# Expert tiles of 256 rows become pairs of 128-row tiles of two experts, with biases in the last weight row

**Profile.** How to read it: one execution, slowest core, us unless ns; L and a number is a source line. 1 busy time by engine, 2 the same in 40 slices (tenths; PEclk the granted TensorE clock), 3 DMA queues, 4 the chain that set the end, 5 groups by cost and what they waited for, 6 DMA issues and landing times.

```text
span 888.0 us, 19486 instructions
## 1 busy us (share of the span) xinstructions
PE 704.0 (79%) x4422; PEld 596.0 (67%) x4422; DVE 672.8 (76%) x1859; ACT 471.6 (53%) x1340; POOL 659.1 (74%) x516
## 2 busy tenths in 40 slices
PE   0425463005999999789999997999999999999996
PEld 0314342004888888678888886788888888888885
DVE  5789999002898887669888875788888888888884
ACT  2658786204899998879899898111112121111110
POOL 0277777777777776788888888888888888888860
PEclk9999999999999999989999999899999999999997
DMA  9722365824777877679898988333334433334330
GB/s 255 290 96 105 119 218 211 299 92 144 230 244 242 245 238 231 196 175 214 201 214 201 206 202 185 37 52 60 62 64 80 69 59 62 61 60 62 62 53 24
DMA packets 132227, 131.49 MB, mean 148 GB/s; under 512 B 16736, under 2 KB 121568, under 8 KB 132064
## 3 DMA queue, kind: packets, MB, share of 16 engines
q1 hardware_dynamic: 83040, 93.33, 35.2%
q0 software_dynamic: 49152, 37.78, 22.2%
HBM read 64.66 MB, written 66.39 MB: 148 GB/s over the span
## 4 chain that ended last, share of the span: by engine, by line
PE 42%; POOL 28%; issue 13%; DMA 7%; ACT 5%; SPq 3%; DVE 2%; ACTq 1%; DVEq 0%; POOLq 0%
POOL expert_rows L397 28%; PE bank L747 7%; PE ob L772 6%; PE bank L750 6%; DMA xin<-expert_rows 5%; PE kvb L720 3%; PE bank L736 3%; PE bank L730 2%; PE kvb L802 2%; PE ob L759 2%; PE kvb L674 2%; PE kvb L804 2%; PE bank L713 2%; PE bank L677 1%; PE ob L684 1%
## 5 line engine op out<-in xcount | busy, mean ns | idle before, releaser
L415 POOL DMA_INDIRECT xres<-expert_out,gidx x256 | 404.9, 1582 | 80.3 <-issue 77.5
L397 POOL DMA_INDIRECT expert_rows<-xr,sidx x256 | 254.0, 992 | 119.9 <-issue 81.4
L1064 DVE TENSOR_SCALAR glu<-kvb,wslot 128x256 f32<-128x256 f32 x192 | 92.7, 483 | 118.3 <-PE kvb L674 62.1
L667 PE MATMUL bank<-cst,xin 128*128 128x128 f32 x384 | 78.5, 288 | 68.2 <-DMA xin<-expert_rows 66.9
L522 ACT ACTIVATE yo<-ob,xin 128x128 f32<-128x128 f32 x384 | 125.1, 394 | 5.1 <-PE ob L684 2.8
L674 PE MATMUL kvb<-xT,wslot 128*128 128x256 f32 x384 | 118.2, 390 | 5.4 <-issue 4.8
L684 PEld LDWEIGHTS ob<-wslot,hid 128*128 128x128 f32 x768 | 111.9, 191 | 15.4 <-DVE hid L1077 4.5
L510 ACT ACTIVATE xT<-bank 128x256 f32<-128x256 f32 x192 | 80.0, 416 | 73.5 <-PE bank L667 65.9
L684 PE MATMUL ob<-wslot,hid 128*128 128x128 f32 x768 | 117.4, 276 | 0.5 <-DVE hid L1077 0.5
L677 PE MATMUL bank<-xT,wslot 128*128 128x256 f32 x384 | 115.6, 383 | 0.0
L504 ACT ACTIVATE wslot<-W 128x386 f32 x192 | 107.1, 559 | 1.0 <-ACT W L496 1.0
(11 more groups left out here) (151 smaller groups left out, 1291.7 us busy)
## 6 DMA issues: line engine op xcount, KB each, us to landing
xin<-expert_rows SPq DMA_DIRECT2D x192, 160.0 KB
expert_out<-yo SPq DMA_DIRECT2D x192, 128.0 KB
expert_rows<-zeros SPq DMA_DIRECT2D x66, 160.0 KB, 2.2
W<-weights SPq DMA_DIRECT2D x1, 6176.0 KB, 19.4
spill<-xc SPq DMA_DIRECT2D x16, 320.0 KB, 2.2
expert_rows<-xr,sidx POOLq DMA_INDIRECT x256
xres<-expert_out,gidx POOLq DMA_INDIRECT x256
xc<-spill SPq DMA_DIRECT2D x16, 256.0 KB, 3.1
```

Of the source, the lines that this page charges most:

```text
L397: pool.indirect_dma_start(out=xs[g][:, :], out_offset=bass.IndirectOffsetOnAxis(ap=sidx[:, n:n + 1], axis=0), in_=row(s * TPS + t, 0, ROW) ...
L415: pool.indirect_dma_start(out=xres[:, (s * TPS + t) * E:(s * TPS + t + 1) * E], out_offset=None, in_=yd[g][:, :], in_offset=bass.IndirectO ...
L667: m = pe.transpose(XTB[q % 2][:, i * P:(i + 1) * P], xin[q][:, i * ROW:i * ROW + E], ident)
L1064: TS(glu[u][:], GLB[u][:, 0:FT], wslot[q % BUFS][:, WROW - 2:WROW - 1], LIMIT, ALU.add, ALU.min).then_inc(glu_ready, 1)
```

**Starting point.**

| what | us |
|---|---|
| median of three runs | 888.81 |
| the profiled execution | 890.01, span 888.0 |
| busy PE / DVE / ACT / POOL | 704.0 / 672.8 / 471.6 / 659.1 |
| routing, VectorE and ScalarE busy | about 0 to 155 |
| tiles of group 0 | 211 to 372 |
| tiles of group 1 | 382 to 548 |
| attention | 548 to 888, PE busy 325.7 |
| 256 scatters (L397), mean of one | 0.992, 254.0 in all |
| 256 gathers (L415), mean of one | 1.582, 404.9 in all |
| DVE, 128x512 from PSUM (L1152), mean | 0.685 |
| DVE, hidden product 128x256 (L1077), mean | 0.418 |
| ACT, weight copy 128x386 (L504), mean | 0.559 |

**Computes.**

```python
# x: (16, 512, 128), f32
xn = layernorm(x)                                # mean and variance over the last axis
out = x + linear_attention(xn) + (xn + moe(xn))
# linear_attention: 16 heads of 8, elu(q)+1, elu(k)+1, chunked causal sum, num / den, W_out
# moe, per token, E = 32 experts, K = 4, H = F = 128:
t = rmsnorm(xn) * norm_scale
g = t @ gate_w.T + gate_b
vals, idx = top_k(g, 4); w = softmax(vals); combine = scatter(w at idx)
h1 = einsum('th,efh->tef', t, w1) + b1
glu = minimum(h1[..., ::2], 7); lin = clip(h1[..., 1::2], -7, 7)
h = glu * sigmoid(1.702 * glu) * (lin + 1)
moe = einsum('tef,ehf->th', h * combine, w2) + combine @ b2
```

**Patch.** The tile is now 128 rows, and the loop takes two tiles at once, each with its own expert. The bound on the number of tiles gives 160 tiles, so 80 pairs, per group. Both halves of a pair's up projections (gate and linear) go to one PSUM bank and are clamped by one VectorE instruction. Weights are multiplied by the norm scale and centred by a matmul, the last row of each weight takes the bias (through a small DRAM table), and the last column of each token row is 1. Of the four weight copies of two pairs, VectorE takes the first half of each pair and every other second half, ScalarE the remaining one. The places of all tokens (`gidx`) are computed between the routing and the tile loop.

```diff
-FT = 256
-SUB = FT // P
+FT = P
-PART = 8
+PART = 32
-NT = -(-((CAP * TOPK + NE * (FT - 1)) // FT) // BODY) * BODY
-TILES = GROUPS * NT
-WROW = 2 * FF + E + 2
+NT = -(-((CAP * TOPK + NE * (FT - 1)) // FT) // (2 * BODY)) * BODY
+PAIRS = GROUPS * NT
+WROW = 2 * FF + E
...
 # sync, start
                              x_d[:, i * part * TPS:(i + 1) * part * TPS, :]).then_inc(x_loaded[i], 16)
+            sp.dma_start(b1s[:], b1).then_inc(b1_loaded, 16)
             sp.wait_ge(fills_ready, 1)
...
+            sp.wait_ge(bias_ready, 1)
+            sp.dma_start(b1_row, b1s[:]).then_inc(b1_kept, 16)
...
-                sp.dma_start(xin[q][:], xs[g][ds(rows[q], FT), :].rearrange("(p s) e -> p (s e)", p=P)
-                             ).then_inc(xs_loaded[q], 16)
+                for h in range(2):
+                    sp.dma_start(xin[q][:, h * ROW:(h + 1) * ROW], xs[g][ds(rows[2 * q + h], FT), :]
+                                 ).then_inc(xs_loaded[q], 16)
...
+            sp.wait_ge(b1_kept, 16)
+            sp.wait_ge(w1_ready, NE // 2)
+            sp.dma_start(W3[P - 1:P, :, 0:2 * FF], b1_row.unsqueeze(0)).then_inc(b1_in, 16)
...
 # scalar
-            act.activation(w1, w1, ACT.Copy, scale=prm[:, P_NS:P_NS + 1]).then_inc(w1_ready, 1)
+            for k in range(NE // 2):
+                act.wait_ge(w1_done, k + 1)
+                act.activation(W3[:, 2 * k:2 * k + 2, 0:2 * FF], WB[k % 4].rearrange("p (n c) -> p n c", n=2),
+                               ACT.Copy).then_inc(w1_ready, 1)
...
-                    if not last or q < BODY - AHEAD:
-                        weights_in(n + (q + AHEAD), q + AHEAD, at[q + AHEAD])
+                    if q % 2 and (not last or q < BODY - AHEAD):
+                        weights_in(n + (q + AHEAD), q + AHEAD, at[q + AHEAD][1])
...
 # tensor
+            for k in range(NE // 2):
+                if k >= 4:
+                    pe.wait_ge(w1_ready, k - 3)
+                pe.matmul(WB[k % 4].rearrange("p (n c) -> p n c", n=2), centre[:], W3[:, 2 * k:2 * k + 2, 0:2 * FF],
+                          start=True, stop=True).then_inc(w1_done, 1)
...
-                pe.matmul(GLB[q % 2][:, 0:FT], wslot[q % BUFS][:, 0:FF], xT[q % BUFS][:],
-                          start=True, stop=True).then_inc(g_done, 1)
-                pe.wait_ge(lin_ready, since(n, 1))
-                pe.matmul(LNB[q % 2][:, 0:FT], wslot[q % BUFS][:, FF:2 * FF], xT[q % BUFS][:],
-                          start=True, stop=True).then_inc(l_done, 1)
+                for h in range(2):
+                    for c in range(2):
+                        m = pe.matmul(GLB[q % 2][:, (2 * c + h) * FT:(2 * c + h + 1) * FT],
+                                      wslot[q % BUFS][:, h * WROW + c * FF:h * WROW + (c + 1) * FF],
+                                      xT[q % BUFS][:, h * FT:(h + 1) * FT], start=True, stop=True)
+                m.then_inc(up_done, 1)
...
 # vector, start
             TS(gatew[:], prm[:, P_GATE:P_GATE + NE], prm[:, P_NS:P_NS + 1], None, ALU.mult).then_inc(consts_ready, 1)
             dve.sem_inc(rank_read, SLOTS)
+            dve.wait_ge(b1_loaded, 16)
+            TS(b1s[:, FF:], b1s[:, FF:], 1.0, None, ALU.add).then_inc(bias_ready, 1)
...
+            dve.wait_ge(rank_step, SEQS * 2)
+            for part in range(PARTS):
+                places(part)
...
+            def weights_in(n, q, es):
+
+                dve.wait_ge(y_done, since(n, BUFS - 1))
+                for h in range(1 if q % 2 else 2):
+                    m = dve.tensor_copy(wslot[q % BUFS][:, h * WROW:(h + 1) * WROW], W[:, ds(es[h] * WROW, WROW)])
+                m.then_inc(w_ready, 1)
...
-                TS(glu[u][:], GLB[u][:, 0:FT], wslot[q % BUFS][:, WROW - 2:WROW - 1], LIMIT, ALU.add, ALU.min
-                   ).then_inc(glu_ready, 1)
...
-                TS(lin[u][:], LNB[u][:, 0:FT], wslot[q % BUFS][:, WROW - 1:WROW], LIMIT + 1.0, ALU.add, ALU.min
-                   ).then_inc(lin_ready, 1)
+                TT(gate_lin[u][:, :, :], GLB[u].rearrange("p (c r) -> p c r", c=2),
+                   limit[:].unsqueeze(2).broadcast_to([P, 2, 2 * FT]), ALU.min).then_inc(up_ready, 1)
```

More of the change, by code:

```diff
@@ L62, with build @@
 P_ALL = P_NS + 1
-def build(nc, x, consts, params, gate_b, b2, weights, out):
+def build(nc, x, consts, params, gate_b, b2, b1, weights, out):
     ds = bass.ds
     xs = [nc.dram_tensor(f"expert_rows{g}", [(NE + 1) * SEG, ROW], F32).ap() for g in range(GROUPS)]
-    yd = [nc.dram_tensor(f"expert_out{g}", [NT * FT, E], F32).ap() for g in range(GROUPS)]
+    yd = [nc.dram_tensor(f"expert_out{g}", [NT * 2 * FT, E], F32).ap() for g in range(GROUPS)]
     spill = nc.dram_tensor("spill", [SEQS * P, SK], F32).ap()
+    b1_row = nc.dram_tensor("b1_row", [NE, 2 * FF], F32).ap()
     x_d = x.rearrange("b (t p) e -> p (b t) e", p=P)
@@ L132, in build @@
         ti = sb("ti", [P, 2, NE], I32)
-        tcol = sb("tcol", [P, 8])
+        past = sb("past", [P, 2, 2, NE])
+        tcol = sb("tcol", [P, 7, 2])
         padtab = sb("padtab", [1, GROUPS * NE], I32)
-        rowtab = sb("rowtab", [1, TILES], I32)
-        etab = sb("etab", [1, TILES + 2 * BODY], I32)
-        gsum = sb("gsum", [P, PART])
+        rowtab = sb("rowtab", [1, 2 * PAIRS], I32)
+        etab = sb("etab", [1, 2 * (PAIRS + 2 * BODY)], I32)
+        gsum = sb("gsum", [P, T * TOPK])
         ones_e = sb("ones_e", [P, NE])
[L140 to L147, removed]
+        xin = pair("xin", [P, 2 * ROW], n=BODY)
+        wslot = pair("wslot", [P, 2 * WROW], n=BUFS)
+        xT = pair("xT", [P, 2 * FT], n=BUFS)
+        gate_lin = pair("gate_lin", [P, 2, 2 * FT])
+        silu = pair("silu", [P, 2 * FT])
+        hid = pair("hid", [P, 2 * FT])
+        yo = pair("yo", [P, 2 * E], n=BUFS)
         rq, eq = xn
@@ L156, in build @@
         att = place[14].rearrange("p (t e) -> p t e", e=E)
[L157 to L160, removed]
+        rest = iter((TPS * OV, TPS * OV, 2 * TPS * H, BY_ROW * P, BY_ROW * E))
+        spot = 15 * L
+        spots = []
+        for width in rest:
+            spots.append(xr[:, spot:spot + width])
+            spot += width
+        vx = [v.rearrange("p (t c) -> p t c", c=OV) for v in spots[0:2]]
+        dn = spots[2].rearrange("p (i t h) -> p i t h", i=2, t=TPS)
+        qrow = spots[3]
+        num = spots[4].rearrange("p (t e) -> p t e", e=E)
         bank = [ctx.enter_context(nc.psum_tensor(f"bank{i}", [P, 512], F32)) for i in range(2)]
@@ L438, in row_tile @@
             def row_tile(s):
-                return lambda t: row(s * TPS + t, 0, E)
+                return lambda t: row(s * TPS + t, 0, E - 1)
             def res_tile(s):
@@ L466, in step @@
                 act.activation(xc[u][:, L:SK], CTB[u][:, 0:P], ACT.Copy).then_inc(ct_ready, 1)
+                if after:
+                    act.wait_ge(norm_done, s + 2)
+                    norm(res_tile(s + 1), s + 1, NB, ONER)
             act.sem_inc(xnT_ready, SLOTS)
@@ L519, in rows_out @@
+            def rows_out(n, q, es, stored):
                 act.wait_ge(y_done, n + 1)
                 act.wait_ge(y_stored[q % BUFS], stored)
-                for i in range(SUB):
-                    m = act.activation(yo[q % BUFS][:, i * E:(i + 1) * E], YB[q % 2][:, i * E:(i + 1) * E], ACT.Copy,
-                                       scale=xin[q][:, ds(e + (i * ROW + E), 1)])
+                for h in range(2):
+                    m = act.activation(yo[q % BUFS][:, h * E:(h + 1) * E], YB[q % 2][:, h * E:(h + 1) * E], ACT.Copy,
+                                       scale=xin[q][:, ds(es[h] + (h * ROW + E), 1)])
@@ L524, in rows_out, with experts @@
                 m.then_inc(y_ready, 1)
-            def experts(n, first, count):
-                at = table(etab[0:1, ds(n, first + count)], mybir.EngineType.Activation, NE - 1)
-                return {i - AHEAD: x for i, x in enumerate(at)}
+            def experts(n, count):
+                at = table(etab[0:1, ds(n * 2, 2 * count)], mybir.EngineType.Activation, NE - 1)
+                return {i - AHEAD: at[2 * i:2 * i + 2] for i in range(count)}
             def tiles(g, i, first=False, last=False):
@@ L548, in _ @@
             for g in range(GROUPS):
-                at = experts(g * NT, 0, 2 * AHEAD)
-                for q in range(AHEAD):
-                    weights_in(g * NT + q, q, at[q])
+                at = experts(g * NT, 2 * AHEAD)
+                weights_in(g * NT + 1, 1, at[1][1])
                 for q in range(AHEAD):
@@ L643, in tables @@
                 pe.wait_ge(tab_step, (g + 1) * TAB_STEPS)
-                pe.transpose(RB[0][0:1, P:2 * P], tcol[:, 6:7], ident)
-                pe.transpose(RB[0][0:1, 2 * P:3 * P], tcol[:, 7:8], ident).then_inc(tabT_done, 1)
+                for c in range(4):
+                    m = pe.transpose(RB[0][0:1, P + c * NT:P + (c + 1) * NT], tcol[0:NT, 5 + c // 2, c % 2:c % 2 + 1],
+                                     ident[0:NT, 0:NT])
+                m.then_inc(tabT_done, 1)
```

(77 more changed lines are left out.)

143 lines of the change are left out of this document (68 added, 75 removed).

**Outcome.** New time over old: 1.008, so slower.

The changed kernel takes 895.75 us (median of 4 runs, 894.24 to 896.7), the kernel before in the same comparison 887.89 us. The ratio is 1.008, with a 95% interval of 1.0041 to 1.0118: about 8 us slower. The forecast was 883 us in a range from 870 to 899, faster.

What follows compares the result with a forecast made beforehand. Tile loop and start gave 888 + 10.9 - 26 = 873 us, but GpSimd's gathers bound the end: 863 + 22.7 gives 885.6 us, less 2 or 3 for slighter contention; forecast 883 us, range 870 to 899.

Steps and rivals of the forecast that it cites:

- the wait for b1: At the start, VectorE waits for b1 queued behind all of x; the first scatter's start moves by about 10.9 us.
- the pair's time: In the second group's tile loop, 1.75 us per pair, so 80 pairs take 140 us, 26 us less.
- the strongest way to the other side: In the tile loop, halved row transfers or VectorE stretch a pair to 2.1 us, ending near 900 us; slower overall 0.15.
- the halved transfers: In the tile loop, halved row transfers were one of two possible causes of a pair taking 2.1 us.
- The gathers were the right wall: At the end, sequence 14's last gather lands near 863 us, ending the kernel at 885.6 us and swallowing most of the gain.
- The room for the extra work: Before the tile loop, placing and centring were to fit into the idle stretch from 155 to 211 us.
- the scatters of the second group: Between the groups, they gate the second group's tiles, so GpSimd's chain also sets when the last tiles start.
- 2.3 us that GpSimd waited ahead of its first gather: Before the gathers, GpSimd gets back 2.3 us of waiting at 376.6 us, so they move by 8.6 us.

**Why the prediction was wrong.**

**The measured loss is the wait for b1.** The change makes VectorE wait for a small load of biases before its first statistics, and that load is issued behind the four large loads of x. The statistics began at 17.8 us in place of 9.4, and the first scatter at 47.1 in place of 38.6 us. The scatters (GpSimd's indirect DMAs that put the token rows into the experts' tables, and for which the tiles of each group wait) follow with hardly a pause, and the last one of group 0 came 9.8 us later (213.8 in place of 204.0 us). So the tiles of group 0 began 10.3 us later, took as long as before (163.3 us from their first to their last matmul in both kernels), and the tiles of group 1 began 9.8 us later. With the wait moved behind the first statistics, and nothing else, the changed kernel took 888.46 us against 888.38 us for the kernel before (ratio 0.9997, 0.9977 to 1.0016); with such a wait alone added to the kernel before, it took 900.48 us against 888.94 us. The prediction had this term and took it as 10.9 us, from the time when all of x had landed before (19.97 us). At the first scatter it measured 8.5, since x had landed by 17.4 us in the changed kernel. The lower mean granted clock (0.962 in place of 0.987) is not the cause: the kernel with the wait moved had 0.964 and took the time of the kernel before.

**The step that failed is the pair's time.** The prediction took 1.75 us a pair (two tiles of 128 rows), added up from VectorE's work, and so 26 us less for the second group's 80 pairs. It measured 2.00 us a pair, and the loop gave back 4.6 us, less than the start had lost. That turned a forecast of faster into slower. The prediction named a longer pair as the strongest way to the other side (2.1 us, ending near 900 us) and gave slower a chance of 0.15. The sum for the engines' arithmetic was near the mark: away from the heads of the bodies (a body is 8 pairs, one pass of the program's loop) a pair took 1.7 and 1.8 us in alternation, and VectorE's copy took 377 ns, even less than assumed. The time is lost at the heads of the bodies, where three of eight pairs took for example 3.1, 2.1 and 2.6 us. What was left out is the work beside the arithmetic:

- SyncE. A pair needs two row loads and one store, 0.5 to 0.6 us each to issue, so 1.71 us a pair and 13.7 us for 8 pairs. The table of 16 row numbers adds 1.7 us a body and a wait for ScalarE 1.0 us: 16.45 us. The prediction named the halved transfers as a risk and put no time of SyncE's stream in the sum. With one issue for the two row loads of a pair (the first tile's rows read twice, so the same bytes) and SyncE idle for a quarter of the time, the loop of the second group took 151.6 us in place of 158.2 from first to last turn.
- The table reads. Once a body they stop the engine's own stream: 1.15 us on VectorE, which had none before, 1.73 us on ScalarE in place of 1.03, and 1.16 us on SyncE in place of 0.71. The chain that ended last ran through all three within one body. With VectorE's read taken away beside the one issue the stretch took 148.3 us, with ScalarE's as well 145.9; in group 0 it was 151.6, 146.4 and 141.5 us, from 155.9. These are single runs, and in group 1 the steps are no larger than what one unchanged loop showed between two profiles. VectorE's alone, with SyncE as it is, gave nothing (160.4 us).
- The rest, 145.9 us in group 1 and 141.5 in group 0 against 79 x 1.75 = 138 us, is not settled. The half-wide matmuls are little of it: the 8 of a pair ran in 1.06 us, where a tile's 4 took 1.02 before. No run takes SyncE's table away or makes the transfers larger.

By the Trainium skill (DMA: Bandwidth & Descriptors, "Issuing engines are not separate DMA queues") the time a sequencer needs to start a DMA is usually small beside the DMA; the trace agrees for the single load, with 0.33 us for the instruction and 2.36 us for the row load behind it (the chain at 450.99 us). It is not small beside the loop: 3 issues fill 1.71 of 2.00 us a pair. The same page ("Latency and other measured facts") gives about 600 ns as the floor of a `tensor_load`; the trace does not agree: 4 entries took 0.30 us on SyncE, and the time grows with the entries that are read, to 1.73 us for 24.

**The gathers were the right wall, and the kernel did not reach it.** The gathers are GpSimd's indirect loads of the expert outputs, and each sequence's final sum waits for its own. The prediction said that they would swallow most of a shorter tile stage, and put the end at 885.6 us for that. In the changed kernel the sum of sequence 14 waits for nothing. But with one issue for the row loads and no expert tables (one run, which leaves out the second tile's rows and the choice of the expert) the loop was 12.3 us shorter, the sum waited 3.51 us, by the code for its gather, and the span was 885.1 us, 8.3 us less. So even the loop as predicted would have ended near there, with the start delay still in it; this is an estimate, no run has that loop.

**The room for the extra work held, and another gate came to the fore.** Computing all places before the loop and centring the weights ran from 164 to about 195 us and 164 to 181 us, ahead of the last scatter of group 0 at 213.8 us, which gates its rows. The prediction let the scatters of the second group set when its tiles start. Before, the last scatter was issued at 373.4 us and the tiles of group 0 ended at 373.2, so the two came together. In the changed kernel the scatter was issued at 379.9 us, only 6.5 us later, and the tiles of group 0 ended at 383.5, after which the second group's first rows came. The prediction also counted on 2.3 us that GpSimd waited ahead of its first gather; that wait grew to 5.8 us, as the gathers wait for group 0's stores. A shorter loop in group 0 gave little of this back: with one issue for the row loads and no expert tables it ended at 369 us, but the last scatter was then issued at 382.4, and the second group began at 388.4 us, where the changed kernel began it at 388.9.

**What to carry to other kernels.**

Ask of every wait at the start of a kernel which loads stand ahead in the queue: a load of 32 KB, needed only later, cost 8 us here because the first work waited for it behind 4 MB. Follow such a delay to the end stage by stage, as another engine's work can become the gate on the way. When a loop is cut into smaller pieces, add up the issuing engine's stream as well, DMA issues and register reads, and set it beside the compute engines for one body. Where several engines' streams lie close together, as here, removing one of them can show little; take them away one on top of the other.

**What the runs showed of the hardware.**

- A read of a table in SBUF into registers stalls the engine that issues it, and longer with more entries: 0.30 us for 4 (SyncE), 0.71 us for 8 (SyncE), 1.03 us for 12 (ScalarE), 1.16 us for 16 (SyncE; VectorE 1.15) and 1.73 us for 24 (ScalarE). That is about 0.07 us an entry.
- Two loads of 128 rows issue in 0.85 us, one load of as many bytes in 0.37 us.
- Half-wide f32 matmuls cost TensorE little: 8 passes of 128 columns ran in 1.06 us, where the profile before has 4 of 256 columns in two groups that start 0.43 us apart, 0.60 and 0.59 us long.
- In the changed kernel the granted clock was 0.63 of full speed between 170 and 220 us, where TensorE was busy for 11 of 50 us; between 205 and 220 us, where it did nothing, it was 0.50, the level of 1.2 GHz, and 0.98 in the tiles of group 0 behind it.
- A VectorE copy of 128x384 f32 from SBUF to SBUF took 377 ns, where ScalarE took 521 ns for one of the same size.
